# Expert tiles of a transformer block: row transposes and their copy ahead of the down product

**Profile.** One profiled execution on the slowest core, in us unless ns is written; L12 is line 12 of the kernel. 1 busy time (PEld: TensorE's weight loads), 2 busy tenths in 40 slices (PEclk: granted clock), 3 DMA queues, 4 the chain that ended last, 5 costly groups with the idle time before them and its releaser, 6 DMA issues. The chain is left out here.

```text
span 2638.3 us, 37491 instructions
## 1 busy us (share of the span) xinstructions
PE 1982.0 (75%) x10384; PEld 1427.8 (54%) x10384; DVE 1455.6 (55%) x4818; ACT 1071.1 (41%) x2162; POOL 937.9 (36%) x1307
## 2 busy tenths in 40 slices
PE   4777787768888888878888887978788787657710
PEld 3555545545656565746556564746556574546610
DVE  3655656574656565574656566575656566513322
ACT  3343434434545453535445353535445353223300
POOL 2113233232221313152433526153442516144467
PEclk9778787878888897979888788969888788889965
DMA  5010101021313131142323232142323222255543
GB/s 179 1 40 33 40 25 48 24 73 48 99 39 99 39 94 51 53 142 73 110 68 106 72 101 84 55 134 73 118 68 98 81 88 88 94 161 181 174 124 115
DMA packets 172248, 224.00 MB, mean 85 GB/s; under 512 B 21872, under 2 KB 151424, under 8 KB 170512
## 3 DMA queue, kind: packets, MB, share of 16 engines
q1 hardware_dynamic: 147472, 154.46, 18.6%
q0 software_dynamic: 24576, 67.14, 7.9%
HBM read 129.16 MB, written 100.75 MB: 87 GB/s over the span
## 5 line engine op out<-in xcount | busy, mean ns | idle before, releaser
L910 ACT ACTIVATE probs<-ps_t 128x512 f32<-128x512 f32 (+1 forms) x768 | 394.4, 527 | 732.7 <-PE ps_t L542 728.2
L1141 DVE CUSTOM_DVE_ANT_0 ps_s<-ps_s,mask 128x512 f32<-128x512 f32 (+3 forms) x1024 | 488.6, 512 | 203.7 <-PE ps_s L529 197.1
L529 PE MATMUL ps_s<-KT,QT 128*128 128x256 f32 (+2 forms) x1024 | 406.0, 445 | 150.5 <-DVE mmax L1141 139.9
L542 PE MATMUL ps_t<-QT,KT 128*128 128x256 f32 (+2 forms) x1024 | 399.9, 440 | 53.9 <-DVE QT L1163 36.6
L1647 POOL DMA_INDIRECT sorted_x<-h_tok,place_u x256 | 255.0, 996 | 465.7 <-DVE place_u L1422 394.3
L529 PEld LDWEIGHTS ps_s<-KT,QT 128*128 128x128 f32 x1024 | 241.4, 247 | 266.6 <-DVE mmax L1141 236.2
L592 PE MATMUL ps_m<-w_exp,hT 128*128 x1280 | 337.2, 410 | 54.5 <-ACT hT L900 46.3
L542 PEld LDWEIGHTS ps_t<-QT,KT 128*128 128x128 f32 x1024 | 236.8, 245 | 130.5 <-DVE QT L1163 90.1
L592 PEld LDWEIGHTS ps_m<-w_exp,hT 128*128 128x128 f32 x1280 | 248.1, 204 | 109.1 <-issue 78.0
L1624 POOL TENSOR_SCALAR_AFFINE_SELECT probs<-probs 128x384 f32<-128x384 f32 x256 | 135.8, 530 | 446.8 <-ACT probs L910 445.9
L1663 POOL DMA_INDIRECT yg<-sorted_y,row_y x256 | 246.5, 963 | 92.7 <-issue 60.3
(11 more groups left out here) (170 smaller groups left out, 2833.9 us busy)
## 6 DMA issues: line engine op xcount, KB each, us to landing
xs<-sorted_x SPq DMA_DIRECT2D x320, 128.0 KB
sorted_y<-ye SPq DMA_DIRECT2D x160, 256.0 KB, 2.1
x_in<-x SPq DMA_DIRECT2D x16, 512.0 KB, 4.4
x<-x SPq DMA_DIRECT2D x16, 512.0 KB, 4.2
x_dram<-x SPq DMA_DIRECT2D x16, 512.0 KB, 5.3
sorted_x<-zeros SPq DMA_DIRECT2D x64, 128.0 KB
xc<-x_dram SPq DMA_DIRECT2D x64, 128.0 KB, 3.2
y<-xc SPq DMA_DIRECT2D x64, 128.0 KB, 1.7
```

The lines of the kernel that those rows point to most:

```text
L529: ins = mm(bank[:, at:at + n], QT[:, p, qt * P:(qt + 1) * P], KT[:, h, 0:n], start=True, stop=True)
L542: ins = mm(bank[:, at:at + SEQ - q0], KT[:, h, kt * P:(kt + 1) * P], QT[:, p, q0:SEQ], start=True, stop=True)
L910: nc.scalar.activation(probs[:, h % PROB_BUFS, at:at + n], ps_t[:, f % 2, 0:n], ACT.Exp, scale=SCALE)\
L1141: ins = nc.vector.tensor_tensor_reduce(out=ps_s[:, f % 2, at:at + n], in0=ps_s[:, f % 2, at:at + n], in1=mask[:, SEQ - n:SEQ], scale=1.0, ...
```

**Timings so far.**

- median of 3 runs: 2646.93 us
- the profiled execution's own time: 2640.37 us
- its span in the profile: 2638.3 us
- PE / PEld busy: 1982.0 us (75%) / 1427.8 us (54%)
- DVE / ACT / POOL busy: 1455.6 us (55%) / 1071.1 us (41%) / 937.9 us (36%)
- mean granted clock: 0.837
- 2360 to 2400 us (last part): PE / DVE / ACT / POOL busy: 31.62 / 12.73 / 14.78 / 20.13 us of 40, clock 1.00, DMA share 0.61

**Reference program.**

```
h = layernorm(x) * (1 + ca) + sa
x = x + ga * attention(h)                      # 16 heads of 16
h = layernorm(x) * (1 + cb) + sb
combine = route(h)                             # top 2 of 4 groups, top 4 experts, weights
for e in range(16):
    g = h @ w_gate[e].T                        # 256 -> 128
    u = h @ w_up[e].T
    y_e = silu(g) * u @ w_down[e].T            # 128 -> 256
    out = out + combine[:, e:e + 1] * y_e
x = x + gb * out
```

**Patch.** In `slot_b`, on TensorE, the row transposes of pair q+1 are issued ahead of the down product of pair q-1; on ScalarE the copy of those rows comes ahead of the copy of the down product. Waits, buffers, instructions and their number stay as they are.

```diff
@@ tensor engine @@
             def slot_b(q):
+                if not last_duo(q):
+                    x_transposes(q + 1)
                 if not first_duo(q):
                     down(q - 1)
-                if not last_duo(q):
-                    x_transposes(q + 1)
@@ scalar engine @@
             def slot_b(q):
+                if not last_duo(q):
+                    x_out(q + 1)
                 if not first_duo(q):
                     y_out(q - 1)
-                if not last_duo(q):
-                    x_out(q + 1)
```

**Outcome.** Run time stayed within half a per cent, down by 0.40%.

The kernel after took 2634.3 us (median of 8 runs, 2631.09 to 2642.16) against 2645.89 us before on the same chip; the ratio is 0.9960, interval [0.9946, 0.9974]. On a second chip it took 2632.51 against 2642.5 us, 0.9968 [0.9957, 0.9979]. So it is 0.3 to 0.4% faster, some 8 to 11 us. The profiled execution took 2631.42 us, its span is 2629.7 us; the mean granted clock is 0.835, before it was 0.837.

The account below looks back on a forecast made before the run. It took two register reads on TensorE's queue to bound the last part's 4.76 us slots, saving 0, and gave the other 120 slots nothing. So it forecast no change, 2645 us, range 2618 to 2655.

Parts of the forecast that it names:

- Two register reads limit the slot of the last part, not the row copy: Last part, forty slots: two offset reads on TensorE's queue explain the whole 1.39 us before the product; swap saves 0.
- the row copy: Rival, last part: row copy is the limit, 38 times about 0.9 us come off, some 34 us, 2612 us; chance about 0.2.
- The other 120 slots gain nothing, since the swapped work stays one block between the same neighbours: Slots outside the last part: 1.03 us down product and 0.60 us row transposes stay one block; given no gain.
- Slower by late row loads: Last part: store ahead of row loads waits 0.4 us longer; 0.5 us in half of 40 slots, ten more microseconds, 2656 us.
- no change: Whole kernel: time within 0.2% of before, forecast 2645 us; chance 0.53.

**Why the prediction was right about the last part and wrong about the tails.**

**Two register reads limit the slot of the last part, not the row copy: right.** Before the change the gate and up product began 1.39 us after the activation transposes. I read this as the time of two reads of expert offsets into registers by TensorE's queue, and took the wait that the profile puts down to the row copy (ScalarE's copy of the transposed rows) for the last semaphore seen. With the swap the row copy came 0.9 us sooner, and the slot stayed 4.77 us. With the swap in the last part alone the kernel took 2641.93 us against 2643.49 us, ratio 0.9997 [0.9987, 1.0007]. With the old order and the reads put ahead of the transposes the slot fell to 4.12 us, and only then was the row copy the limit. The trace bears out the sum, before and after alike (medians of the last part): the first read starts with the transposes, the second 0.65 us later and takes 0.30 us, and the product starts 0.45 us after its end. That I took the price from SyncE's queue, where two row loads fill 1.43 us, was partly luck: that stretch holds two issues of 0.34 us and only one read, as the read of the first load ends ahead of it. The Trainium skill, "DMA: Bandwidth & Descriptors", section "Latency and other measured facts", gives a floor of about 600 ns for a `tensor_load`. Here the read itself took 0.30 us, half of that, and the measurement decides; only the distance from one read to the next, 0.65 us, comes near it.

**The other 120 slots gain nothing, since the swapped work stays one block between the same neighbours: wrong.** This is the step that failed. I looked at the two engines of the diff and not at the queue that waits for them. With the swap only in the 96 slots in tails (what follows the attention of a sequence) the kernel took 2637.24 us, 0.9977 [0.9964, 0.9990]; with it only in the 24 slots beside attention 1.0002 [0.9990, 1.0013]. The main cause of the 0.4% is SyncE's timing: its store waits for the result copy, which the swap makes half a microsecond later, and the row loads behind that store then no longer begin just as TensorE's queue reads an expert offset. Such a read took 0.585 us in the third slot of a tail and now takes 0.298 us, and the slot fell from 9.31 to 9.04 us. With the old order on TensorE and ScalarE, and SyncE alone made to wait that half microsecond in the tails, the kernel took 2632.57 us, 0.9960 [0.9947, 0.9973], the whole gain.

**Settled only in part: how 3 us of shorter slots become 8 to 11 us.** The shorter slots add up to 11 x 0.27 = 3.0 us. The rest goes, as far as the runs show, with TensorE's granted clock: on the second chip its mean was 0.832 in the runs before, 0.836 after and 0.838 with the store made late. The sixth slot of a tail takes 8.8 us at a clock of 1.00 and 10.4 us at 0.84, both in one profile of the kernel before. With the reads in their old place it was the long form in 22 of 55 tails where the row loads come at their old time, and in 8 of 44 with the swap or the later store. The tails of sequences 4 to 14 together took 853.2 to 854.8 us in five profiles of the first kind, and 845.5 to 851.5 us in four of the second. In those four, sequence 5 was also 3.6 us shorter (139.2 to 135.6 us), 0.3 us of it its third slot, and the end of sequence 15, up to its routing, by 2.5 us (50.8 to 48.3 us, though two profiles of the old order have 49.4 and 49.9 us), where the same matmuls ran at a granted clock of 0.75 instead of 0.50. But with the swap and the reads put ahead as well, sequence 5 took 139.2, 135.1 and 139.8 us. So the clock is higher in the mean, and that a shorter third slot makes it so was only argued: with the store made late in the tail of sequence 4 alone, sequence 5 took 138.8 us, and the kernel 0.9998 [0.9990, 1.0007]. That run says nothing of the sixth slot, which is the short form in sequences 4 to 7 of all nine profiles. The Trainium skill, "TensorE: Matmul & The Clock Gate", section "What's actually happening", calls the warm-up "run-variable". The trace agrees in that the clock differs between executions: sequence 10 took 150.16 us at a clock of 0.82 and 146.72 us at 0.87 in two executions of the kernel before.

**Slower by late row loads: right as a mechanism, far too large here.** I priced it at 10 us. In the last part the store did come 0.4 us later, and the transposes wanted their rows 0.9 us sooner, but the waits for rows there came to 1.1 us. Where the slot was made shorter by earlier reads, the price was paid: 27.4 us of waits for rows with the swap against 5.6 us with the old order.

**Time and chances.** I forecast 2645 us, with a range of 2618 to 2655 us, and gave 0.53 to no change and 0.31 to faster. The measured 2634.3 us lies in the range, 10.7 us under the time forecast, but by luck: the range reached that low for the row copy, which gave nothing, and the gain came from slots to which I gave none. The chance of 0.53 for no change was too high, since it rested on a sum for the last part that was right and on a zero for the tails that nothing in the rows bore out.

**What to carry to other kernels.**

When a diff swaps two operations, follow what waits for each of them on every queue: here a store that came half a microsecond later was enough for the whole gain, and could be had with one wait and no reordering. A gap that a profile gives to the last semaphore may belong to instructions of the queue itself; look for register reads between two matmuls, and issue them ahead of the wait that they stand behind. In this kernel that was worth more than the change (0.9893 alone, 0.9860 with the swap, 0.9838 with the row loads ahead of the store as well), as long as it was not done beside attention, where reading ahead cost 0.4 to 0.5% (0.9945 against 0.9893 with the old order, 0.9903 against 0.9860 with the swap). Where a saving is small, look at the granted clock of slots that repeat before a whole time is put down to it.

**What the runs showed of the hardware.**

- An offset read into a register by TensorE's queue takes 0.30 us and, with what belongs to it, 0.65 us to the next one. It took 0.50 to 0.59 us when SyncE began to issue a row load, itself with an address from a register, from 0.03 us before to 0.24 us after its start: 30 of 39 cases in the tails before. An issue of a store of results, at a fixed address, lengthened it in none of 50 cases. Why, no run here shows.
- One kernel has several patterns of granted clock. Sequence 10 differs by 3.4 us between two executions of the kernel before, about as much as the 3.0 us of the swap's shorter slots over the whole kernel, and the sixth slot of a tail takes 8.8 us at a clock of 1.00 or 10.4 us at 0.84. In 35 runs of the kernel before on one chip the mean clock lay between 0.829 and 0.838.
